# Attention block: one exponential for both heads in the last twelve steps, sums in one bank, the last maxima placed by two engines

**Trace summary.** The page is one execution under the profiler, slowest core; times in us unless marked ns, Lnnn a source line. Parts: engine busy times, 40 slices in busy tenths (PEclk is TensorE's granted clock), DMA queues, the critical chain, the costliest instruction groups (busy, mean ns, idle before and its releaser), DMA issues.

```text
span 122.7 us, 3127 instructions; the slowest of 8 cores (121.4 to 122.7 us)
## 1 busy us (share of the span) xinstructions
PE 113.1 (92%) x1153; PEld 49.9 (41%) x1153; DVE 103.4 (84%) x185; ACT 89.0 (73%) x179; POOL 40.9 (33%) x114
## 2 busy tenths in 40 slices
PE   6999998999899999998999998998998999999940
PEld 2376453567433333333432333433323434474530
DVE  4037788998799979899999899999899899859952
ACT  4036566450998899899999999999989999871020
POOL 7701905502225013885783502501650010100000
PEclk9999999999999999999999999999999999999995
DMA  3993432433557733000002130000000000000001
GB/s 95 179 298 113 137 81 87 118 110 76 146 140 246 159 64 113 4 0 5 0 0 39 30 120 11 5 0 0 5 3 0 5 0 0 5 0 0 3 0 43
DMA packets 4997, 7.49 MB, mean 61 GB/s; under 512 B 962, under 2 KB 3346, under 8 KB 4982
## 3 DMA queue, kind: packets, MB, share of 16 engines
q1 hardware_dynamic: 4982, 7.29, 22.7%
HBM read 5.75 MB, written 1.53 MB: 59 GB/s over the span
## 4 chain that ended last, share of the span: by engine, by line
PE 68%; ACT 18%; DVE 7%; issue 4%; DVEq 0%; ACTq 0%
PE ps L649 19%; ACT probs L863 12%; PE ps L632 11%; PE ps L598 10%; PE ps L442 9%; DVE pmax L968 4%; PE ps L493 3%; PE ps L461 2%; PE ps L552 2%; PE ps L545 2%; ACT outT L874 1%; PE ps L679 1%; PE ps L448 1%; ACT KS L832 1%; ACT k_wide L828 1%
## 5 line engine op out<-in xcount | busy, mean ns | idle before, releaser
L968 DVE TENSOR_REDUCE pmax<-ps 128x2 f32<-128x1024 f32 x64 | 75.0, 1218 | 5.4 <-PE ps L598 5.0
L863 ACT ACTIVATE probs<-ps 128x512 f32<-128x512 f32 x128 | 67.2, 607 | 2.9 <-PE ps L632 2.7
L649 PE MATMUL ps<-probs,VS 128*9 128x256 f32 x512 | 38.3, 381 | 1.6 <-ACT outT L874 1.6
L632 PE MATMUL ps<-QS,KS 51*128 51x256 bf16 x256 | 34.8, 272 | 1.2 <-ACT probs L863 0.6
L598 PE MATMUL ps<-KS,QS 51*128 51x512 bf16 x128 | 34.9, 384 | 0.5 <-ACT KS L832 0.2
L632 PEld LDWEIGHTS ps<-QS,KS 51*128 51x128 bf16 x256 | 13.8, 94 | 27.8 <-issue 10.5
L1241 POOL COPY QS<-mrows 3x64 bf16<-3x64 bf16 x52 | 11.9, 229 | 10.4 <-DVE mrows L982 7.8
L649 PEld LDWEIGHTS ps<-probs,VS 128*9 128x9 f32 x512 | 8.4, 88 | 15.3 <-ACT probs L863 9.3
L598 PEld LDWEIGHTS ps<-KS,QS 51*128 51x128 bf16 x128 | 10.1, 93 | 7.7 <-DVE pmax L968 3.8
L442 PE MATMUL ps<-warm 128*128 128x512 bf16 x37 | 10.6, 453 | 1.0 <-DVE warm L934 1.0
L1227 POOL TENSOR_TENSOR mparts<-negm,zeros 128x4 bf16<-128x4 f32 x7 | 1.5, 213 | 25.9 <-DVE negm L975 25.9
(11 more groups left out here) (146 smaller groups left out, 112.9 us busy)
## 6 DMA issues: line engine op xcount, KB each, us to landing
k_parts<-k_bf SPq DMA_DIRECT2D x8, 120.0 KB
KS<-k_parts SPq DMA_DIRECT2D x10, 96.0 KB
KS<-k_parts SPq DMA_DIRECT2D x10, 64.0 KB
late_sb<-w_late SPq DMA_DIRECT2D x1, 579.5 KB, 10.9
x_sb<-xT SPq DMA_DIRECT2D x2, 256.0 KB, 4.5
x_sb<-xT SPq DMA_DIRECT2D x1, 512.0 KB, 6.9
tab_sb<-tables SPq DMA_DIRECT2D x1, 512.0 KB, 6.1
KS<-k_parts SPq DMA_DIRECT2D x10, 32.0 KB
```

The source lines that it names most:

```text
L632: mm = pe.matmul(bank(b)[:, half * SQ:(half + 1) * SQ], KS[rows, unit, kb * P:(kb + 1) * P], QS[rows, unit, :], start=True, stop=True)
L649: mm = pe.matmul(ps[tile * QUAD:tile * QUAD + VW, PVB, 0:SQ], VS[:, 2 * pairs + half, 2 * unit + g, :], probs[:, j % PROBS, g, half * SQ:( ...
L863: act.activation(probs[:, j % PROBS, g, :], bank(b), ACT.Exp, scale=INV_TEMP).then_inc(ring_read, 1)
L968: dve.tensor_reduce(pmax[:, unit % 2, 2 * qt:2 * qt + 2, kc], ps[:, b:b + 2, :], AX.X, ALU.max).then_inc(r_used, 1)
```

**Starting point.**

| | before |
|---|---|
| time, median of 3 | 124.47 us |
| time of the profiled execution | 124.47 us |
| its span, slowest core | 122.7 us |
| spans of all cores | 121.4 to 122.7 us |
| TensorE busy | 113.1 us (92%) |
| VectorE busy | 103.4 us (84%) |
| ScalarE busy | 89.0 us (73%) |
| GpSimd busy | 40.9 us (33%) |

**Task.**

```python
query = qt_c + qt_r                       # [1, 16 heads, 2048, 8]
key = kt_c + kt_r
attn = jnp.einsum('bhqd,bhkd->bhqk', query, key) / scale
attn = jax.nn.softmax(attn, axis=-1)
out = jnp.einsum('bhqk,bhkd->bhqd', attn, value)
out = out.transpose(0, 2, 1, 3).reshape(b, s, d_model) @ Wo_w + Wo_b
x = _layernorm(x + out)
x = _layernorm(x + quantised(x) @ quantised(weight).T + bias)
```

**Modification.** In steps 52 to 63 one exponential reads two neighbouring banks, both heads' 1024 columns, where there were two exponentials of 512 columns. These steps take turns on three pairs of banks, (2, 3), (4, 5) and (0, 1). The second of them, step 53, is filled only once the last maximum has been read. Denominators and numerators of a group of units are now made together, in the two halves of bank 7: for the first group after the first pair of steps, for the second group after the fourth pair. Of the eight small copies that place the last unit's maxima, VectorE makes four and GpSimd four. The first half of the output projection is written to bank 7, the last unit's denominators to banks 4 and 6, and the products of zeros to bank 5.

```diff
-RING_END = (R0, R0 + 1)
+RING_END = ((R0, R0 + 1), (R0 + 2, R0 + 3), (0, 1))
...
         else:
-            turn = (RING_TAIL - start) % len(RING)
-            b = (RING_END + RING[turn:] + RING[:turn])[(n - RING_TAIL) % (len(RING_END) + len(RING))]
+            step, g = divmod(n - RING_TAIL, 2)
+            b = RING_END[step % len(RING_END)][g]
...
-        WO_BANK = DEN_BANK, NUM_BANK = (R0 + 2, R0 + 3)
+        SUMS_BANK = RING[0]
+        WO_BANK = (RING[0], R0 + 1)
         LAST_BANK = (0, 1)
-        LAST_DEN_BANK = (R0 + 1, PVB)
+        LAST_DEN_BANK = (R0 + 2, PVB)
...
-                def sum_pairs(job, bank_used, weight):
+                def sum_pairs(job):
 
                     pe.wait_ge(r_used, STEPS)
                     pe.wait_ge(out_evac, sums_units(job)[-1] + 1)
-                    for u in sums_units(job):
-                        q = (u % 4) * QUAD
-                        mm = pe.matmul(ps[q:q + QUAD, bank_used, job * SQ:(job + 1) * SQ], weight, outT[:, u, :],
-                                       start=True, stop=True)
-                    return mm
-
-                def sum_denominators(job):
-                    if job:
-                        pe.wait_ge(inv_ready, job)
-                    sum_pairs(job, DEN_BANK, sel_den).then_inc(den_full, 1)
-
-                def sum_numerators(job):
                     if job:
                         pe.wait_ge(oT_ready, job)
-                    sum_pairs(job, NUM_BANK, sel_num).then_inc(num_full, 1)
+                    for half, weight in enumerate((sel_den, sel_num)):
+                        for u in sums_units(job):
+                            q = (u % 4) * QUAD
+                            mm = pe.matmul(ps[q:q + QUAD, SUMS_BANK, half * SQ:(half + 1) * SQ], weight, outT[:, u, :],
+                                           start=True, stop=True)
+                    mm.then_inc(sums_full, 1)
...
                     for step in (j, j + 1):
+                        if step == TAIL + 1:
+                            pe.wait_ge(r_used, STEPS)
                         banks = [next_bank(), next_bank()]
...
                     tail_pair(j)
-                    if j == TAIL:
-                        sum_denominators(0)
-                    if j == TAIL + 2:
-                        sum_numerators(0)
+                    if j == TAIL + 0:
+                        pe.wait_ge(ring_read, slots_before("exps", TAIL - 1))
+                        sum_pairs(0)
                     if j == TAIL + 6:
-                        sum_denominators(1)
-                    if j == TAIL + 8:
-                        sum_numerators(1)
+                        sum_pairs(1)
...
                 for _ in range(END_FILLERS):
-                    zero_product(RING[0])
+                    zero_product(R0 + 3)
...
+                    if j >= TAIL:
+                        (b, _), _ = ring.next(), ring.next()
+                        act.wait_ge(ring_full, ring.count)
+                        act.activation(probs[:, j % PROBS, :, :], ps[:, b:b + 2, :], ACT.Exp,
+                                       scale=INV_TEMP).then_inc(ring_read, 2)
+                        return
...
                 def place_last():
                     dve.wait_ge(m_turned, NP)
                     for k in range(P // QUAD):
-                        for g in range(2):
+                        for g in range(1):
...
                     pool.wait_ge(m_turned, unit + 1)
                     for k in range(P // QUAD):
-                        for g in range(1 if unit == 0 else 2):
+                        for g in {0: (0,), LAST_UNIT: (1,)}.get(unit, (0, 1)):
...
                 pool.wait_ge(bias_added, 1)
+                place_max(LAST_UNIT)
+                pool.wait_ge(max_set, 8 * NP)
                 pool.memset(oT[last_rows, 1, :], 0.0).then_inc(consts_set, 1)
```

More of the change, by code:

```diff
@@ L282, in build @@
         pv_done, out_evac = sem("pv_done"), sem("out_evac")
-        den_full, num_full = sem("den_full"), sem("num_full")
+        sums_full = sem("sums_full")
         inv_ready, oT_ready, oT_biased = [sem(n) for n in ("inv_ready", "oT_ready", "oT_biased")]
@@ L794, in _ @@
                 for _ in range(END_FILLERS):
-                    zero_product(RING[0])
+                    zero_product(R0 + 3)
                 pe.wait_ge(rows_loaded, 16 * 2)
                 pe.wait_ge(ones_row_set, 1)
+                pe.wait_ge(partial_read, QT)
                 for t in range(QT):
@@ L1005, in divide @@
                 def divide(job):
-                    rows, cols = sums_rows(job), slice(job * SQ, (job + 1) * SQ)
-                    dve.wait_ge(den_full, job + 1)
-                    dve.reciprocal(den_inv[rows, job, :], ps[rows, DEN_BANK, cols]).then_inc(inv_ready, 1)
+                    rows = sums_rows(job)
+                    dve.wait_ge(sums_full, job + 1)
+                    dve.reciprocal(den_inv[rows, job, :], ps[rows, SUMS_BANK, 0:SQ]).then_inc(inv_ready, 1)
                     dve.wait_ge(inv_ready, job + 1)
-                    dve.wait_ge(num_full, job + 1)
-                    dve.tensor_tensor(oT[rows, job, :], ps[rows, NUM_BANK, cols], den_inv[rows, job, :],
+                    dve.tensor_tensor(oT[rows, job, :], ps[rows, SUMS_BANK, SQ:2 * SQ], den_inv[rows, job, :],
                                       ALU.mult).then_inc(oT_ready, 1)
```

**Effect.** Slower: a run takes 0.57% more time than it did.

The changed kernel takes 125.16 us (median of 4 runs, 124.95 to 125.21) against 124.48 us before: a ratio of 1.0057, 95% interval 1.0043 to 1.0071. It is 0.7 us slower, just past the upper end of the predicted range.

A forecast was written before the change was run, and what follows sets the result against it. Nearly level ScalarE and TensorE lead to the last product, on which the end hangs: ScalarE's 98.0 + 10 x 0.92 = 107.2 gives about 107.7, TensorE's sum 107.8, against 107.65 before; predicted 124.6 us, range 124.1 to 125.15.

The forecast's parts named there:

- That ScalarE's saving would be used up: Last stage: ten to twelve wide exponentials save 0.8 to 1.0 us on ScalarE, which idles 1.2 us, about the saving.
- TensorE's sum: Last stage: TensorE's work is the same as before, and by its own sum the last product ends at 107.8 us.
- About 0.5 us of waiting comes: TensorE at 94.8 us: step 53's fills wait for the last maximum, ending at 95.31 us; about 0.5 us of waiting.
- 0.28 that goes: TensorE at 100.68 us: the 0.28 us lost to a wait before goes with the third pair of banks.
- ScalarE would end at 107.2: End of ScalarE's last stage: 98.0 + 10 x 0.92 = 107.2 us, with the last product at about 107.7.
- one gap of ScalarE: ScalarE is through with step 53 at about 96.8 us and idles 1.2 us until step 54's fills, near 98.0.
- The joined sums: TensorE after two steps of products: both sums follow together, 16 matmuls in 1.1 us, ahead of step 54's fills.
- A wide exponential costs as much as two: Strongest way to slower: one wide exponential costs two narrow ones; ScalarE ends at 108.0, the kernel at 125.3 us.
- The placing by two engines: Placing of the last maxima: GpSimd's share frees 0.7 us of VectorE, ahead of a wait that was not the last.

**Why the prediction was wrong.**

The prediction was 124.6 us, within 0.2% of before as the likeliest case, up to 125.15; measured were 125.16 us, 0.57% slower.

**The main cause.** In the last twelve steps the end is set by TensorE's row of work, and the new choice of banks makes it stand idle for the last maximum: the scores of step 53, the second of the twelve, go to banks that VectorE is still reading. TensorE waits 0.44 us, and the products behind it start 0.63 us later. With that wait alone added to the kernel before, it took 125.00 us, a ratio of 1.0055, where the whole change has 1.0057. With the changed kernel left as it is but for one product put ahead of the wait, it took 124.60 us against 124.44 of before, and 125.16 for the changed kernel as it was.

**That ScalarE's saving would be used up: right in the main.** The prediction put one 1024-column exponential at a period of 0.92 instead of 1.00 us for two of 512, by adding twice the difference between a 512-column and a 256-column instruction (0.61 - 0.40 us). The trace shows 0.92. It also said that TensorE's sum is as long as before and would use the saving up. With the wait filled and the first sums moved, the kernel took 124.66 us with wide exponentials and 124.68 with narrow ones: there the wide exponential is worth nothing that the times show. In the changed kernel itself it was worth something, as ScalarE had stood still there: with two exponentials put back it took 125.36 instead of 125.16 us. On ScalarE's price per column, the Trainium skill, page "ScalarE: Activation LUTs", section "What ACT_TABLE_LOAD costs", has 0.833 ns an element in a lane for every function; the trace agrees, with (1033 - 606) / 512 = 0.834 ns.

**"About 0.5 us of waiting comes", against 0.28 that goes: mis-sized.** These two terms of the prediction's sum for TensorE failed first. What comes is 0.63 us: the products that start at 95.07 us before start at 95.70. Besides the wait of 0.44 us, cutting the row of eight scores in two costs time: as one row they took 0.61 us, as two rows of four 0.39 us each, 0.17 more together. The Trainium skill, page "TensorE: Matmul & The Clock Gate", section "Step-by-step: what each phase is for", says that only a matmul with another right behind it hides its drain; the 0.17 us agree in kind. The prediction took TensorE's later wait for a free bank, 0.28 us, to go with the third pair of banks. It did not go. The scores of steps 58 and 59 took 0.78 us up to the next products, where it was 1.04 before and is 0.54 without a wait: the exponential that frees the bank, that of step 56, came late behind ScalarE's gap. The 0.26 us given back are near the 0.28 by luck. With 0.07 us of smaller differences, TensorE was 0.44 us late at the start of the products of steps 62 and 63 (107.04 against 106.60), where the prediction's sum had left it some 0.15 to 0.2 behind.

**"ScalarE would end at 107.2": it ended at 107.63, and the last product had to wait for it.** The prediction had one gap of ScalarE, 1.2 us until 98.0. It was 1.07 us until 98.09, near enough, but a second of 0.17 us came, which the prediction did not have: the second group's joined sums, 12 matmuls, stand ahead of step 60's scores as the first group's 16 stand ahead of step 54's. The ten exponentials after the first gap took 5.60 + 3.77 = 9.37 us to the end of the last, not 9.2. So the last two products took 1.20 us (107.11 to 108.31) in place of 0.98, another 0.22 us, a term that the prediction put at nothing: 0.44 + 0.22 = 0.66, the whole of what the last product is late.

**The joined sums** are the smaller part. With the first ones moved behind the next scores, the changed kernel took 124.98 instead of 125.16 us, though ScalarE's gap of 1.07 us shrank to 0.21. Most of that gap only moved: the run has gaps of 0.21, 0.47 and 0.30 us in its place. It was a symptom of TensorE's lateness more than a cost of its own.

**"A wide exponential costs as much as two": fell.** This was the strongest way to a slower kernel that the prediction named. With two exponentials put back into the changed kernel it took 125.36 us, slower still. The price that the prediction gave this case, 125.3 us, is near that run's, but the kernel reached 125.16 by another way, with wide exponentials as short as forecast.

**The placing by two engines: right.** VectorE's copies ended at 96.74 + 0.94 = 97.68 us and GpSimd's at 96.84 + 1.09 = 97.93, where eight on VectorE ended at 96.73 + 1.59 = 98.32. The scores that need them start at 99.07, so neither was the last wait.

**What stays open.** With both moves, the product ahead of the wait and the first sums behind the next scores, the kernel is still 0.2 us over before. TensorE pays there for rows cut short (some 0.2 us, as with the product alone), for 0.16 us behind VectorE's copy out of bank 6, and for 0.21 us at the last two products, where the last exponential ends at 107.02 us just ahead of a product that starts at 107.07. It ends there because its group of four began only when step 60's scores came, behind the 12 joined sums. These three are read from the trace; moving the second sums was not tried, nor was another pair of banks for step 53, which would have needed no wait for the last maximum.

**What to carry to other kernels.**

When two engines are nearly level, work out both rows from end to end: a saving on one of them is worth only the slack of the other, and an idle stretch put into the tighter row costs its length and the cut of the row, less what a later wait gives back (here 0.63 us less 0.26, and 0.06 with the wait alone). A wait that a new choice of buffers brings should stand behind work that does not need it; here one product moved ahead of it returned 0.56 of 0.68 us. Joining two groups of work of one engine delays whatever stands behind them, even if the sum is the same. And a list of waits without an entry does not show that a row has no wait: compare the distance between two starts with the same rows elsewhere.

**What the runs showed of the hardware.**

A 1024-column exponential that reads two banks took 1.033 us and had a period of 0.92; against a 512-column one of 0.606 us that is 0.834 ns for each further column, so the second bank cost nothing that shows. Eight score matmuls took 0.61 us as one row and 0.39 us for each half when a wait cut them in two. VectorE's small copies of 3 x 64 elements came every 0.20 us alone (eight in 1.59) and four took 0.94 us while GpSimd made four of the same kind beside them; why they stretch was not tested.
